# Message and node windows that wait for one further quad instead of two, in a two-layer graph network kernel

## The edit

AHEAD goes from 2 to 1. The node stage moves one step closer to the edge stage on all engines, and the expansion and the scatter move two steps; LAG goes from 18 to 16, so the pipeline has 114 steps. The parity of the buffers flips for the node stage (an `odd` becomes an `even`), and the unrolled stretch in the middle has eight steps instead of four, from step 68 instead of 72. The diff, cut to its core: the lines left out shift `s - 9` to `s - 8`, `s - 17` to `s - 15` and so on in the same way.

```diff
-AHEAD = 2
-LAG = 18
+AHEAD = 1
+LAG = 16
...
-KEEP_AT = 72
-KEPT_FROM = KEEP_AT - 11
+KEPT_FROM = 61
+KEEP_AT = KEPT_FROM + 7
...
-    for s in range(KEEP_AT, KEEP_AT + 4):
+    for s in range(KEEP_AT, KEEP_AT + 8):
         peeled(s)
-    rounds(KEEP_AT + 4, until, True)
+    rounds(KEEP_AT + 8, until, True)
...
@@ load_windows, load_hidden @@
-                            up_to = j + AHEAD if p == par else j + AHEAD - 1
+                            up_to = j + AHEAD if p != par else j + AHEAD - 1
...
 # SyncE's step
-                        if there(s - 9):
-                            load_x(s - 9, odd)
-                        if there(s - 12) and not kept(s - 12, late):
-                            store_y(s - 12, even)
+                        if there(s - 8):
+                            load_x(s - 8, even)
+                        if there(s - 11) and not kept(s - 11, late):
+                            store_y(s - 11, odd)
                         if even == 0 and there(s):
                             load_ew(pair)
-                        if there(s - 7):
-                            load_windows(s - 7, odd)
-                        if there(s - 15):
-                            load_keys(s - 15, odd)
-                        if there(s - 16):
-                            load_hidden(s - 16, even)
+                        if there(s - 6):
+                            load_windows(s - 6, even)
+                        if there(s - 13):
+                            load_keys(s - 13, odd)
+                        if there(s - 14):
+                            load_hidden(s - 14, even)
                         if there(s - 3):
                             store_msg(s - 3, odd)
-                        if there(s - 13):
-                            store_h1(s - 13, odd)
+                        if there(s - 12):
+                            store_h1(s - 12, even)
...
 # TensorE's step
-                        if there(s - 8):
-                            if there(s - 18):
-                                pe.wait_ge(x_rows, s - 18 + 1)
-                            block_sums(s - 8, even)
+                        if there(s - 7):
+                            if there(s - 16):
+                                pe.wait_ge(x_rows, s - 16 + 1)
+                            block_sums(s - 7, odd)
...
-                            edge_rows(s - 17, odd)
+                            edge_rows(s - 15, odd)
```

More of the change, by code:

```diff
@@ L759, in load_hidden @@
                         for p in range(2):
-                            up_to = q + AHEAD if p == par else q + AHEAD - 1
+                            up_to = q + AHEAD if p != par else q + AHEAD - 1
                             if isinstance(up_to, int):
@@ L821, in step @@
                                 gather(s, even, t)
-                        if there(s - 18):
-                            scatter(s - 18, even)
+                        if there(s - 16):
+                            scatter(s - 16, even)
                     over_steps(pool, step)
@@ L943, in step @@
                     def step(s, even, odd, pair, slot, late):
-                        if there(s - 8):
[L945 to L949, removed]
+                        if there(s - 7):
+                            one_hots(s - 7, odd)
+                        if there(s - 15):
+                            edge_hots(s - 15, odd)
+                        if there(s - 11):
+                            hidden_out(s - 11, odd)
                         if there(s - 3):
                             message(s - 3, odd)
-                        if there(s - 10):
-                            square_root(s - 10, nroot, nsquare, n_root, n_square)
+                        if there(s - 9):
+                            square_root(s - 9, nroot, nsquare, n_root, n_square)
                         if there(s - 1):
                             square_root(s - 1, root[:], square[:], e_root, e_square)
-                        if there(s - 10):
-                            times_var(s - 10, nmv, nsquare, nratio, n_square, n_ratio)
+                        if there(s - 9):
+                            times_var(s - 9, nmv, nsquare, nratio, n_square, n_ratio)
                         if there(s - 2):
@@ L961, in step @@
                             times_var(s - 1, emv[:, odd, :, :], square[:], ratio[:], e_square, e_ratio)
+                        if there(s - 8):
+                            soften(s - 8, nu_ps[:], bm1_low, nlu[:], nsu[:], n_softln, n_mlp, n_soft)
                         if there(s - 9):
-                            soften(s - 9, nu_ps[:], bm1_low, nlu[:], nsu[:], n_softln, n_mlp, n_soft)
-                        if there(s - 10):
-                            correction(s - 10, nratio, nfactor, n_ratio, n_factor)
+                            correction(s - 9, nratio, nfactor, n_ratio, n_factor)
                         if there(s - 1):
                             correction(s - 1, ratio[:], factor[:], e_ratio, e_factor)
[L968 to L971, removed]
+                        if there(s - 10):
+                            node_out(s - 10, even, late)
+                        if there(s - 15):
+                            row_keys(s - 15, odd)
                         if there(s - 1):
                             inverse_root(s - 1, factor[:], root[:], rstd[:], e_factor, e_norm, e_rstd)
[L974 to L979, removed]
+                        if there(s - 9):
+                            inverse_root(s - 9, nfactor, nroot, nrstd, n_factor, None, n_rstd)
+                        if there(s - 6):
+                            window_dst(s - 6, even)
+                        if there(s - 9):
+                            node_norm(s - 9, odd)
                         if there(s - 1):
@@ L982, in step @@
                             soften(s - 1, u_ps[:], bf1_low, ln_out[:], su[:], e_softln, e_filter, e_soft)
-                        if there(s - 9):
-                            residual(s - 9, odd)
+                        if there(s - 8):
+                            residual(s - 8, even)
                         if there(s):
@@ L989, in step @@
                                 take_src(s + 2, even)
-                        if there(s - 9):
-                            dve.wait_ge(n_x1, s - 9 + 1)
-                            row_stats(x1[:, odd, :, :], nstats, n_stats)
+                        if there(s - 8):
+                            dve.wait_ge(n_x1, s - 8 + 1)
+                            row_stats(x1[:, even, :, :], nstats, n_stats)
                         if there(s):
@@ L995, in step @@
                             row_aggr(s, stats, emv[:, even, :, :], e_stats, e_aggr)
-                        if there(s - 9):
-                            wait_used(dve, n_ln, s - 9, 1)
-                            row_aggr(s - 9, nstats, nmv, n_stats, n_aggr)
+                        if there(s - 8):
+                            wait_used(dve, n_ln, s - 8, 1)
+                            row_aggr(s - 8, nstats, nmv, n_stats, n_aggr)
                     nc.vector.memset(row_out[:], 1.0).then_inc(x_ones, 1)
@@ L1062, in step @@
                     def step(s, even, odd, pair, slot, late):
-                        if there(s - 9):
-                            evacuate(s - 9, by_half(aggs[:]), tiles_ps(agg_at), n_agg, n_u, n_aggT)
+                        if there(s - 8):
+                            evacuate(s - 8, by_half(aggs[:]), tiles_ps(agg_at), n_agg, n_u, n_aggT)
                         if there(s - 3):
@@ L1071, in step @@
                             norm_relu(xg[:, even, :, :], rstd, shift, xn, e_norm)
[L1072 to L1077, removed]
+                        if there(s - 8):
+                            clamp(s - 8, nu_ps[:], bm1_top, nclamp[:], n_u, n_clamp)
+                        if there(s - 16):
+                            rows_out(s - 16, even)
+                        if there(s - 10):
+                            evacuate(s - 10, nhT[:], turn_ps[:], n_turned, n_neigh, n_hT, ACT.Relu)
                         if there(s - 1):
                             log_var(s - 1, emv[:, odd, :, :], lnv[:], e_aggr, e_ln)
-                        if there(s - 10):
-                            log_var(s - 10, nmv, nlnv, n_aggr, n_ln)
                         if there(s - 9):
-                            exponential(s - 9, nclamp[:], neu[:], n_clamp, n_exp)
-                        if there(s - 10):
-                            first_root(s - 10, nlnv, nroot, n_ln, n_rstd, n_root)
+                            log_var(s - 9, nmv, nlnv, n_aggr, n_ln)
+                        if there(s - 8):
+                            exponential(s - 8, nclamp[:], neu[:], n_clamp, n_exp)
+                        if there(s - 9):
+                            first_root(s - 9, nlnv, nroot, n_ln, n_rstd, n_root)
                         if there(s - 1):
                             first_root(s - 1, lnv[:], root[:], e_ln, e_rstd, e_root)
```

(50 more changed lines are left out.)

## What the kernel has to compute

```python
h = relu(layernorm(x))
ef = shifted_softplus(gaussian(edge_weight) @ Wf1 + bf1) @ Wf2 + bf2
agg = segment_sum((h @ W_lin.T)[src] * ef, dst)          # messages, summed at their node
x = x + shifted_softplus(agg @ Wm1 + bm1) @ Wm2 + bm2
h = relu(layernorm(x))
neigh = h[dst] @ W_neigh.T + b_neigh                       # node rows, expanded to edges
mean = segment_sum(neigh, src) / max(count(src), 1)
return x + h @ W_self.T + b_self + mean
```

## The kernel as it stood

| what | value |
|---|---|
| time, median of 3 runs | 1727.57 us (1727.44 to 1730.19) |
| the profiled execution's own time | 1730.19 us |
| its span in the profile | 1730.2 us |
| PE busy | 1550.4 us, 90% |
| DVE busy | 1414.7 us, 82% |
| ACT busy | 1137.0 us, 66% |
| POOL busy | 1085.9 us, 63% |
| DMA mean | 189 GB/s |

### One profiled run, no edit

One profiled execution on the slowest core, in us unless ns is written; L12 is line 12 of the kernel. 1 busy time (PEld: TensorE's weight loads), 2 busy tenths in 40 slices (PEclk: granted clock), 3 DMA queues, 4 the chain that ended last, 5 costly groups with the idle time before them and its releaser, 6 DMA issues. The chain is left out here.

```text
span 1730.2 us, 52569 instructions
## 1 busy us (share of the span) xinstructions
PE 1550.4 (90%) x14618; PEld 1214.4 (70%) x14618; DVE 1414.7 (82%) x4723; ACT 1137.0 (66%) x2695; POOL 1085.9 (63%) x943
## 2 busy tenths in 40 slices
PE   3688689999999999999999999999999845998996
PEld 1344457777777777777777777777777744888886
DVE  8998468988888898888898888888988724788886
ACT  6957677877877777777777777777774311344443
POOL 6930543477666666666676677776763463677776
PEclk9889689999999999999999999999999967999999
DMA  3000255777777777777777776777766545899997
GB/s 94 0 1 9 72 138 156 201 219 225 211 227 214 220 225 212 223 217 220 224 216 224 216 205 198 206 202 199 210 188 191 146 142 163 250 281 272 272 280 210
DMA packets 281446, 327.75 MB, mean 189 GB/s; under 512 B 42556, under 2 KB 208958, under 8 KB 281348
## 3 DMA queue, kind: packets, MB, share of 16 engines
q1 hardware_dynamic: 204356, 248.84, 49.6%
q0 software_dynamic: 25248, 52.08, 10.9%
q10 hardware_dynamic: 51744, 25.70, 5.2%
HBM read 206.74 MB, written 119.72 MB: 189 GB/s over the span
## 5 line engine op out<-in xcount | busy, mean ns | idle before, releaser
L803 POOL DMA_INDIRECT xg<-in_x,srcs x392 | 414.3, 1057 | 354.9 <-issue 238.1
L814 POOL DMA_INDIRECT row_table<-row_out,posq x392 | 387.7, 989 | 169.2 <-issue 114.7
L1304 PE MATMUL psum<-bin_rows,bin_hot 64*128 64x129 f32 x3920 | 249.9, 281 | 47.7 <-DVE bin_hot L1276 46.6
L1304 PEld LDWEIGHTS psum<-bin_rows,bin_hot 64*128 64x128 f32 x3920 | 232.2, 192 | 65.5 <-DVE bin_hot L1276 50.9
L1146 PE MATMUL psum<-hwin,hotT 64*128 64x128 f32 x2352 | 165.3, 289 | 16.4 <-DMA hwin<-h_table 13.5
L1146 PEld LDWEIGHTS psum<-hwin,hotT 64*128 64x128 f32 x2352 | 147.1, 196 | 29.7 <-issue 17.5
L1046 ACT ACTIVATE xn<-xg,shift,rstd 128x128 f32<-128x128 f32 x392 | 161.0, 493 | 0.8 <-DVE shift L868 0.6
L1134 PE MATMUL psum<-hot,win 64*128 64x128 f32 x2352 | 159.2, 282 | 1.2 <-DVE hot L898 1.2
L1276 DVE TENSOR_TENSOR bin_hot<-iota,bin_rel 128x1280 f32<-128x1280 f32 x98 | 148.3, 1514 | 4.3
L1134 PEld LDWEIGHTS psum<-hot,win 64*128 64x128 f32 x2352 | 140.3, 189 | 13.4 <-DVE hot L898 1.5
L1112 PEld LDWEIGHTS psum<-wneigh,nhT 128*128 128x128 f32 x784 | 96.1, 192 | 70.3 <-issue 70.0
(11 more groups left out here) (167 smaller groups left out, 3572.8 us busy)
## 6 DMA issues: line engine op xcount, KB each, us to landing
win<-msg_table SPq DMA_DIRECT2D x392, 96.8 KB
hwin<-h_table SPq DMA_DIRECT2D x392, 96.0 KB
bin_rows<-row_table SPq DMA_DIRECT2D x196, 162.5 KB, 3.6
msg_table<-msgw SPq DMA_DIRECT2D x98, 258.0 KB
nx<-in_x_nodes SPq DMA_DIRECT2D x98, 256.0 KB
h_table<-h1s SPq DMA_DIRECT2D x98, 256.0 KB
y_table<-ys SPq DMA_DIRECT2D x61, 256.0 KB
out<-xg ACTq DMA_DIRECT2D x50, 256.0 KB, 4.1
```

The lines of the kernel that those rows point to most:

```text
L803: nc.gpsimd.indirect_dma_start(out=xg[:, par, t, :], out_offset=None, in_=ins["x"], in_offset=bass.IndirectOffsetOnAxis(ap=srcs[:, par, t: ...
L814: nc.gpsimd.indirect_dma_start(out=row_dram, out_offset=bass.IndirectOffsetOnAxis(ap=posq[:, par, t:t + 1], axis=0), in_=row_out[:, par, t ...
L1304: last = nc.tensor.matmul(bank[2 * slot + b][:, h * MW:(h + 1) * MW], bin_hot[half_at(b), slot % 2, w, h * P:(h + 1) * P], bin_rows[half_a ...
```

## Expected

PE was taken as the limit, busy 98% from 250 to 900 us. Four partial steps removed (34.3 us) less two full ones added (23.9 us) gain 10.4 us, giving 1717.5 us, range 1711 to 1725.

## Timing with the edit

The kernel needs nearly the same time, 0.41% less.

| kernel | median | runs | ratio to the kernel before, 95% interval |
|---|---|---|---|
| before | 1727.65 us | 8 | |
| after | 1721.78 us | 8 | 0.9959 [0.9941, 0.9977] |

The change makes the kernel 0.41% faster (0.23% to 0.59%), 5.9 us between the medians. The forecast was 10.4 us. The profiled execution of the changed kernel took 1724.62 us, 2.8 us above its median, with a span of 1720.8 us; the one of before took 1730.19 us, 2.5 us above its own, with a span of 1730.2 us. So the two executions differ by 5.6 us in their own times and by 9.4 us in their spans.

A forecast was written before the change was run, and what follows sets the result against it.

The forecast's parts named there:

- the looser wait: Loads of message and node rows wait for fewer quads; claimed to give nothing by itself, since no wait gets tighter.
- the length of the software pipeline: Pipeline of 116 steps becomes 114: four partial steps go, 34.3 us, two full ones come, 23.9 us; gain 10.4 us.
- edge only: Pipeline steps with edge work alone, 173.9 to 237.2 us: 8 steps of 7.9 us each, one of which goes.
- edge and node: Pipeline steps with edge and node work, 237.2 to 332.1 us: 9 steps of 10.5 us each, one of which goes.
- full: Steps with edge, node and expansion work, 332.1 to 1288.6 us: 80 steps of 12.0 us each; two more come, 23.9 us.
- node and expansion: Pipeline steps after edge work ends, 1288.6 to 1368.3 us: 8 steps of 10.0 us each, one of which goes.
- mostly expansion: Last pipeline steps, 1368.3 to 1421.8 us: 9 steps of 5.9 us each, one of which goes.
- The other side: Full steps lengthen by 0.2 us through opposite buffers or transfer order: 82 lose 16 us, net 1733 us; slower 0.07.
- The unrolled steps: Four more unrolled steps mid-pipeline cost little: they run at 11.75 us as in the loop; only the loop-leaving step took 13.6.
- its price of at most 4.4 us: Expansion alone moved up, by the forecast's step prices: 10.5 + 5.9 - 12.0, 4.4 us faster.

## Review

### Why the forecast had the right sign and mechanism, and one price too high

**The cause of the gain.** The forecast said that the looser wait gives nothing, and that the time comes from the length of the software pipeline: 116 steps become 114, four partial steps go and two full ones come. The runs bear this out. With only the wait loosened and 116 steps kept, the kernel took 0.9988 [0.9974, 1.0003] of the time before; with the node stage moved up and 115 steps it took 0.9965 [0.9952, 0.9978]; with the whole change 0.9959 [0.9941, 0.9977] and, on another chip, 0.9962 [0.9945, 0.9979]. The shorter pipeline is the main cause of the 5.9 and 6.9 us between the medians. About 2 us of each may not be the change's, as said under what stays open: against the kernel before with only VectorE's loop moved, which took 1730.14 us, the changed kernel took 3.7 us less.

**The sum.** The forecast priced each kind of step by the mean of its phase in one trace, and expected 10.4 us. (Its 1717.5 us lie 0.3 us above 1727.57 less 10.4.) The table has the phases in us, from first and last starts of the edge, node and expansion matmuls: the mean of four profiles with 116 steps (the kernel before, wait loosened, eight unrolled, loop moved) and of two of the changed kernel.

| phase | 116 steps | 114 steps | measured | forecast |
|---|---|---|---|---|
| edge only (8 steps, then 7) | 62.6 | 55.9 | -6.7 | -7.9 |
| edge and node (9, then 8) | 95.4 | 85.3 | -10.1 | -10.5 |
| full (80, then 82) | 956.9 | 979.7 | +22.8 | +23.9 |
| node and expansion (8, then 7) | 79.2 | 69.6 | -9.6 | -10.0 |
| mostly expansion (9, then 8) | 53.4 | 50.4 | -3.0 | -5.9 |
| sum | | | -6.6 | -10.4 |

The sum of the measured phases, 6.6 us, agrees with the timed 5.9 and 6.9, more closely than profiles of one kind agree with each other: from the first edge matmul to the last expansion matmul the four with 116 steps took 1244.2 to 1250.2 us, the two of the changed kernel 1238.0 and 1243.6. Three terms came within 1.1 us. The term that failed is the last, with 2.9 of the 3.8 us: the forecast put one mostly-expansion step at 5.9 us, and taking it away gave 3.0. The kernels with only one stage moved say the same. Over all ten profiles the phase took 49.8 to 55.2 us in the six with nine such steps (mean 53.7) and 49.2 to 51.1 us in the four with eight (mean 50.1), 3.6 us apart. A likely reason, not tested, is that the phase isn't paced by steps. In the kernel before PE was busy 34.53 of the 54 us from 1368 to 1422, at a granted clock of 0.73; the expansion waited 13.5 us for its node rows and VectorE 18.1 us for scatters to land, and such times may stay when a step goes:

```profile
...
1368.00:1422.00 54.00, 34.53 (x298) 29.95 (x297) 20.62 (x62) 9.70 (x19) 33.53 (x34) 0.73 0.49 140
...
```

```profile
...
DVE row_out L940 <- DMA row_table<-row_out,posq: 18.1, 4, 5.3
...
PE psum L1146 <- DMA hwin<-h_table: 13.5, 4, 4.8
...
```

The edge-only term was 1.2 us too high as well; the cause is open.

**The other side.** The forecast's way to a slower kernel was a full step longer by 0.2 us, from flipped buffers or transfers in another order. It did not happen: 956.9 us for 80 steps are 11.96 us each, and 979.7 for 82 are 11.95. The flipped buffers were not tried alone; steps of the same length leave them no visible effect.

**The unrolled steps.** The forecast said that four more cost little. Eight unrolled steps alone took 0.9988 [0.9977, 1.0]. Its reading that the loop's steps take 11.75 us and only the one that leaves the loop 13.6 does not hold, though. In the kernel before the 52 steps of the first loop took 11.74 to 13.24 us, 11.96 in the mean. The changed kernel had a step of 13.45 us in its unrolled stretch in one profile, and only 11.7 to 11.8 there in another. With eight unrolled steps alone none of them was long, and one step inside the loop took 15.6. In each of the three long steps (13.6 us in the kernel before, 13.45 and 15.6) PE waited 1.6 to 2.2 us for the same VectorE instruction, which writes the new hidden rows.

**What one profile is worth.** The two spans differ by 9.4 us, near the forecast 10.4, and that is luck: 4.9 us are in the pipeline and 4.5 in the final stage, the same code in all kernels, which took 302 to 311 us in ten profiles. The pipeline itself scatters as well: that of the changed kernel ended 5.9 us apart in its two profiles. Most of this came from the fill, the steps before all three kinds of work run. Between 230 and 312 us the granted TensorE clock was 0.94 in one and 1.00 in the other, and the phase with edge and node work took 87.6 against 82.9 us.

**A hazard that the forecast had no way for.** With the expansion alone moved up by a step the kernel took 1802.96 us, 70 us more than before. The cause is where VectorE's loop of 278 instructions lies in its program. The kernel before with four instructions more ahead of that loop, and nothing else changed, took 1798.39 us in its single run, 65 us more, with 117 packets in an instruction queue instead of 58 and 63.7 us of idle VectorE, in twelve waits ahead of its rounds, instead of 2.9. Of the six places measured (starts at instruction 939, 943, 972, 976, 987 and 991 of the compiled program) only 943 was slow, in two different kernels. The changed kernel's loop starts at 976, 37 instructions later than before, and escapes this. With its loop at 991 instead of 943 the kernel with the expansion alone moved took 0.9945 [0.9925, 0.9965] of the time before. The Trainium skill, "Runtime: NRT & Kernel Launch", section "Instruction fetch mechanics", says that most engines hold 512 instructions in two blocks of 256, and that a branch to code outside them stalls on a fetch. As an estimate from these figures, 278 instructions touch three blocks at some places and two at others. The runs agree as far as they go: 0.48 MB more in the instruction queue comes with the idle time ahead of the rounds. Where the blocks begin, no run here shows.

**What stays open.** With the node stage alone moved up the kernel gained 0.35% (0.22% to 0.48%), with the expansion alone moved up, and VectorE's loop at a harmless place, 0.55% (0.35% to 0.75%), and with both only 0.41% and 0.38%. The halves don't add up, and the expansion's alone beats its price of at most 4.4 us. Three kernels with 116 steps and a small edit should equal the kernel before: the wait loosened, eight steps unrolled, VectorE's loop moved by 48 instructions. They were all 0.12% to 0.14% under it, with intervals that just reach 1, so a part of each gain of this size, about 2 us, may not be the change's. Against the last of the three, which has the same 48 instructions added, the expansion's half gained about 7 us, give or take 4, an estimate from the two ratios and their intervals; its price of 4.4 us is not excluded then. The profiles do not place the gain of either half: their pipelines took 1249.3 and 1246.3 us, against 1247.5 in the mean of the four profiles with 116 steps, in executions that were 3.8 and 7.2 us slower than their kernels' medians.

### What to carry to other kernels

In a software pipeline, price a shorter lag by phases: a partial step removed at fill and at drain, less a full step added. The drain, where engines wait for transfers, gave back less than its mean step here, 3.0 us and not 5.9. Do not read a gain of a few us from one profile: two profiles of one kernel differed by 5.9 us at the end of the pipeline. After any edit that moves instructions ahead of a long loop, compare the packets of the instruction queues; a doubled count beside idle time at the start of each round points to the loop's place and not to the edit, and some cheap instructions ahead of the loop test it.

### What the runs showed of the hardware

Four instructions ahead of a loop of 278 on VectorE cost 65 us of 1734 (13 rounds, with twelve waits of 5.3 us in the mean between them), and 48 instructions left the time at 0.9986 [0.9971, 1.0001]. With 96 waits added the compiled program of VectorE grew by 48 instructions only. The same kernel took 1727.65 us on one chip and 1733 to 1734 on the others. In the fill of the pipeline the granted TensorE clock differs from execution to execution of one kernel: 0.94 and 1.00 between 230 and 312 us, where PE did 529 and 595 matmuls in the same busy time.
